# Moving the low halves of the expert weights, the next scan and the exponential table in a fused RWKV and mixture-of-experts layer

**Profiler page.** The page is one execution under the profiler, slowest core; times in us unless marked ns, Lnnn a source line. Parts: engine busy times, 40 slices in busy tenths (PEclk is TensorE's granted clock), DMA queues, the critical chain, the costliest instruction groups (busy, mean ns, idle before and its releaser), DMA issues.

```text
span 365.2 us, 9176 instructions
## 1 busy us (share of the span) xinstructions
PE 314.2 (86%) x2796; PEld 238.5 (65%) x2796; DVE 298.8 (82%) x959; ACT 217.7 (60%) x414; POOL 179.5 (49%) x200
## 2 busy tenths in 40 slices
PE   2786999999998999997787989999999999996750
PEld 1252584775746757567464879999899999992320
DVE  2799999999899999999797659999787888870595
ACT  1606658577486674866824657777677777760053
POOL 0020114562644627436266657777777777773210
PEclk9955999999999999999998999999999999999695
DMA  7402002040220301201003337423533231112935
GB/s 214 146 0 86 3 29 90 8 118 22 59 89 6 108 32 58 87 0 39 24 24 101 87 87 165 109 68 97 138 87 97 66 92 51 41 36 69 351 100 173
DMA packets 30698, 29.72 MB, mean 81 GB/s; under 512 B 4524, under 2 KB 25261, under 8 KB 30528
## 3 DMA queue, kind: packets, MB, share of 16 engines
q1 hardware_dynamic: 26112, 20.66, 20.6%
q0 software_dynamic: 4544, 8.54, 7.0%
HBM read 17.34 MB, written 12.75 MB: 82 GB/s over the span
## 4 chain that ended last, share of the span: by engine, by line
PE 40%; DVE 39%; issue 6%; ACT 5%; POOL 4%; DMA 4%; DVEq 0%; SPq 0%; POOLq 0%; ACTq 0%
PE ps L550 14%; PE ps L532 14%; DVE inverse L868 4%; DVE state L846 3%; DVE state L837 3%; PE ps L517 3%; DVE state L818 2%; POOL ap_ L1385 2%; DMA xt<-in_xT 2%; ACT x L670 2%; PE ps L445 2%; PE ps L615 2%; PE ps L436 2%; DVE bst L923 2%; POOL num L1391 2%
## 5 line engine op out<-in xcount | busy, mean ns | idle before, releaser
L1441 POOL DMA_INDIRECT routed_y<-ys,unit_id x78 | 81.3, 1043 | 26.8 <-issue 25.3
L445 PEld LDWEIGHTS ps<-sh_raw,hid 128*128 128x128 f32 x512 | 65.3, 192 | 16.1 <-ACT hid L691 6.4
L1409 POOL DMA_INDIRECT sorted_x<-rows,slot x64 | 66.9, 1045 | 17.9 <-issue 15.8
L445 PE MATMUL ps<-sh_raw,hid 128*128 128x128 f32 x512 | 68.0, 278 | 5.0 <-ACT hid L691 5.0
L691 ACT ACTIVATE hid<-ps 128x512 f32<-128x512 f32 x64 | 37.5, 597 | 37.2 <-PE ps L436 37.1
L550 PE MATMUL ps<-rt_w,relu 128*128 x936 | 59.1, 219 | 0.2
L532 PE MATMUL ps<-ux,rt_w 128*128 128x256 f16 x468 | 57.5, 273 | 0.0
L550 PEld LDWEIGHTS ps<-rt_w,relu 128*128 128x128 f16 x936 | 55.6, 98 | 1.6 <-issue 0.5
L1302 DVE SCALAR_TENSOR_TENSOR relu<-hid,relu 128x512 f16<-128x512 f32 x78 | 54.4, 698 | 2.7
L436 PE MATMUL ps<-x1t,sh_w 128*128 128x512 f16 x192 | 51.8, 386 | 0.0
L532 PEld LDWEIGHTS ps<-ux,rt_w 128*128 x468 | 44.0, 98 | 5.1
(11 more groups left out here) (167 smaller groups left out, 466.4 us busy)
## 6 DMA issues: line engine op xcount, KB each, us to landing
xs<-sorted_x SPq DMA_DIRECT2D x39, 132.0 KB
rt_w<-routed_y SPq DMA_DIRECT2D x8, 512.0 KB, 7.4
xt<-in_xT SPq DMA_DIRECT2D x8, 256.5 KB, 3.2
stage<-in_w_rt SPq DMA_DIRECT2D x8, 256.0 KB, 2.8
raw_proj<-in_w_rt SPq DMA_DIRECT2D x8, 256.0 KB, 3.4
out<-base SPq DMA_DIRECT2D x8, 256.0 KB, 2.3
routed_y<-ys,unit_id POOLq DMA_INDIRECT x78, 2.4
sorted_x<-pad SPq DMA_DIRECT2D x9, 132.0 KB
```

The source lines that it names most:

```text
L445: mm = nc.tensor.matmul(Y[:, t * C:(t + 1) * C], HID[f % 4][:, t * P:(t + 1) * P], sh_raw[:, 1, f * P:(f + 1) * P], start=(f == 0 and t == ...
L1409: g_.indirect_dma_start(sorted_x, bass.IndirectOffsetOnAxis(ap=slot[c.par][:, k, t:t + 1].bitcast(U32), axis=0), rows[c.par][:, t, :], Non ...
L1441: g_.indirect_dma_start(routed_y, bass.IndirectOffsetOnAxis(ap=unit_id[:, n % MR, k:k + 1].bitcast(U32), axis=0), ys[n % YR][:, k, :], Non ...
```

**Timings so far.**

| what | us |
| --- | --- |
| time, median of 3 | 368.21 (366.81 to 368.26) |
| the profiled execution, time / span | 367.03 / 365.2 |
| TensorE (PE) busy | 314.2 (86%) |
| VectorE (DVE) busy | 298.8 (82%) |
| ScalarE (ACT) busy | 217.7 (60%) |
| GpSimd (POOL) busy | 179.5 (49%) |
| chain that ended last, share of the span | PE 40%, DVE 39%, issue 6%, ACT 5% |
| 75 to 110 us (middle chunks): PE / DVE / ACT busy of 35.0 | 32.69 / 32.65 / 25.39 |
| 200 to 220 us (last step, first units): PE / DVE / ACT busy of 20.0 | 18.91 / 12.45 / 11.85 |
| 230 to 340 us (units): PE / DVE / ACT busy of 110.0 | 104.28 / 84.72 / 72.07 |

**Task.**

```python
def layer(x):                                   # x: (4, 1024, 128), 4096 tokens
    xx = shift_one_token(x)
    k, v, r = (mix(x, xx, m) @ W.T for m, W in ((mk, W_key), (mv, W_value), (mr, W_receptance)))
    for t in range(T):                          # per channel; o is the running maximum
        no = max(o, u + k[t]);   A, B = exp(o - no), exp(u + k[t] - no)
        y[t] = (A * p + B * v[t]) / (A * q + B)
        no2 = max(w + o, k[t]);  A2, B2 = exp(w + o - no2), exp(k[t] - no2)
        p, q, o = A2 * p + B2 * v[t], A2 * q + B2, no2
    x = layernorm(x + (sigmoid(r) * y) @ W_output.T)
    shared = sum(gelu(x @ Wfc_sh[n].T) @ Wproj_sh[n].T for n in range(2))
    top = top_2(sigmoid(x @ centroids.T + bias))         # of 8 experts, weights by softmax
    routed = sum(weight[e] * (gelu(x @ Wfc_r[e].T) @ Wproj_r[e].T) for e in top)
    return layernorm(x + shared + routed)
```

**Patch.**

- The low halves of the weights are no longer made one expert's first half in each chunk's step and the second halves in the last step: all eight experts, both halves each, are made in the last step, six ahead of the router's choice and two behind it. For this the staged float32 weights of all experts are kept, in one pool with the low halves, and each chunk loads its expert's weights in one transfer, without a wait for VectorE.
- ScalarE writes an expert's high half in one instruction of 1024 columns in place of two of 512.
- TensorE issues the K product for chunk k before the last two shared projections of the step, and VectorE runs the running-maximum scan of chunk k ahead of the split of the rows, where the low half was; the next step begins with the differences alone. Where there is no q (the first step), the K product stays last and the scan follows the split.
- ScalarE runs an eighth of the state exponential, and with it the load of the exponential table, ahead of the normalised tiles; the rest and the other exponential follow the tiles, and the copy of the turned tiles comes behind both.
- In the last step TensorE runs the first product of unit 0 behind the seventh shared projection instead of behind the fourth first product of the shared experts.

```diff
@@ -104,9 +104,11 @@
         cent_raw = sb("cent_raw", [P, E])
         cent_w = sb("cent_w", [P, 2, E], F16)
         bias_row = sb("bias_row", [P, TILES * E])
-        stage = [sb(f"stage{i}", [P, FF]) for i in range(2)]
-        raw_proj = sb("raw_proj", [P, E, FF])
-        rt_w = sb("rt_w", [P, E, 2, 2 * FF], F16)
+        rt_h = sb("rt_h", [P, E, 2 * FF], F16)
+        pool_w = sb("pool_w", [P, E * 2 * FF + FF])
+        stage = pool_w[:, FF:FF + E * 2 * FF].rearrange("p (e n) -> p e n", n=2 * FF)
+        rt_l = pool_w[:, 0:E * 2 * FF].bitcast(F16).rearrange("p (e n) -> p e n", n=4 * FF)[:, :, 0:2 * FF]
+        rt_w = [rt_h, rt_l]
 
         xt = [sb(f"xt{i}", [P, CH + 1]) for i in range(2)]
         state = [sb(f"state{i}", [P, 3, CH + 1]) for i in range(2)]
...
@@ -326,11 +327,8 @@
                     sp.wait_ge(att_ready, c.n - 1)
                 src = xT[:, bass.ds(c.half, 1), c.par * CH:c.par * CH + CH + 1]
                 sp.dma_start(xt[c.par][:, :], src.rearrange("p a n -> p (a n)")).then_inc(xt_in[c.par], 16)
-                if not first:
-                    sp.wait_ge(w_low, c.n - 1)
-                w = w_rt[bass.ds(c.n, 1), :, :].rearrange("a p n -> (a p) n")
-                sp.dma_start(stage[c.par][:, :], w[:, 0:FF]).then_inc(stage_in[c.par], 16)
-                sp.dma_start(raw_proj[:, bass.ds(c.n, 1), :].rearrange("p a n -> p (a n)"), w[:, FF:2 * FF]).then_inc(stage_in[c.par], 16)
+                sp.dma_start(stage[:, bass.ds(c.n, 1), :].rearrange("p a n -> p (a n)"),
+                             w_rt[bass.ds(c.n, 1), :, :].rearrange("a p n -> (a p) n")).then_inc(stage_in[c.par], 16)
 
             sp.dma_start(att_raw[:, :, :], w_att).then_inc(att_in, 16)
             sp.dma_start(vec[:, :], vecs).then_inc(att_in, 16)
@@ -469,12 +467,14 @@
                         mix_x(n, 1, V, v_ready)
                     if f == 5 and c is not None:
                         attend_out(c)
+                    if f == SF - 1 and q is not None and k is not None:
+                        mix_k(k)
                     if q is not None:
                         if f > 0:
                             shared_proj(q, f - 1)
                         if f == 5 and c is not None:
                             rank(q)
-                if k is not None:
+                if q is None:
                     mix_k(k)
                 if c is not None:
                     turn(c)
@@ -496,14 +496,14 @@
                 shared_fc(q, 2)
                 shared_proj(q, 1)
                 shared_fc(q, 3)
-                pe.wait_ge(w_low, E)
-                unit_fc(0, first)
                 for f in range(2, SF - 1):
                     shared_proj(q, f)
                     if f + 2 < SF:
                         shared_fc(q, f + 2)
                     if f == 4:
                         rank(q)
+                pe.wait_ge(w_low, E)
+                unit_fc(0, first)
                 unit_turn(1)
                 shared_proj(q, SF - 1)
                 return words, first
...
@@ -643,9 +641,11 @@
                 act.wait_ge(first_relu, d + 1)
                 act.wait_ge(relu_done, d + 1)
 
-            def exps_state():
-
-                nc.scalar.activation(expd[:, :, 0, :], relu[:, :, 0, :], ACT.Exp, scale=-1.0).then_inc(exp_state, 1)
+            def exps_state(part=slice(0, CH)):
+
+                ins = nc.scalar.activation(expd[:, :, 0, part], relu[:, :, 0, part], ACT.Exp, scale=-1.0)
+                if part.stop == CH:
+                    ins.then_inc(exp_state, 1)
 
             def exps_out():
 
@@ -658,11 +658,10 @@
 
             def high_weights(c):
 
-                act.wait_ge(stage_in[c.par], c.half * 32 + 32)
-                high = rt_w[:, bass.ds(c.n, 1), 0, :].rearrange("p a n -> p (a n)")
-                raw = raw_proj[:, bass.ds(c.n, 1), :].rearrange("p a n -> p (a n)")
-                nc.scalar.activation(high[:, 0:FF], stage[c.par][:, :], ACT.Copy, scale=SW).then_inc(w_high, 1)
-                nc.scalar.activation(high[:, FF:2 * FF], raw, ACT.Copy, scale=SW).then_inc(w_high, 1)
+                act.wait_ge(stage_in[c.par], c.half * 16 + 16)
+                high, raw = (x[:, bass.ds(c.n, 1), :].rearrange("p a n -> p (a n)") for x in (rt_h, stage))
+                nc.scalar.activation(high, raw,
+                                     ACT.Copy, scale=SW).then_inc(w_high, 1)
 
             def normalise(c):
                 act.wait_ge(norm_done, c.n * 2 + 2)
@@ -735,15 +734,16 @@
                         weigh(q)
                     if q is not None:
                         shared_gelu(q, SF - 2 + s)
+                if n is not None:
+                    act.wait_ge(relu_done, n.n * 2 + 2)
+                    exps_state(slice(0, CH // 8))
                 if c is not None:
                     normalise(c)
                 if n is not None:
-                    act.wait_ge(relu_done, n.n * 2 + 2)
-                    exps_state()
+                    exps_state(slice(CH // 8, CH))
+                    exps_out()
                 if c is not None:
                     copy_turned(c)
-                if n is not None:
-                    exps_out()
                 if n is not None:
                     gates(n)
 
@@ -809,6 +809,11 @@
 
             def scan_max(c):
 
+                scan_k(c)
+                differences(c)
+
+            def scan_k(c):
+
                 S = state[c.par]
                 if c.par == 1:
                     dve.wait_ge(o_done, c.n)
@@ -816,6 +821,10 @@
                     dve.wait_ge(carried, c.half + 1)
                 dve.wait_ge(k_ready, c.n + 1)
                 v.tensor_tensor_scan(S[:, 0, 1:CH + 1], w_row[:, :], K, S[:, 0, 0:1], ALU.add, ALU.max).then_inc(o_done, 1)
+
+            def differences(c):
+
+                S = state[c.par]
                 dve.wait_ge(o_done, c.n + 1)
                 v.scalar_tensor_tensor(out=diff[:, 0, :], in0=S[:, 0, 0:CH], scalar=neg_w[:, 0:1], in1=K,
                                        op0=ALU.add, op1=ALU.subtract).then_inc(diff_done, 1)
@@ -936,17 +945,13 @@
                     v.scalar_tensor_tensor(out=rows_h[c.par][:, half, C:2 * C], in0=x, scalar=SX, in1=rows_h[c.par][:, half, 0:C],
                                            op0=ALU.mult, op1=ALU.subtract).then_inc(rows_done, 1)
 
-            def low_weights(c):
-
-                high, low = (rt_w[:, bass.ds(c.n, 1), s, :].rearrange("p a n -> p (a n)") for s in range(2))
-                dve.wait_ge(w_high, c.n * 2 + 2)
-                v.scalar_tensor_tensor(out=low[:, 0:FF], in0=stage[c.par][:, :], scalar=SW, in1=high[:, 0:FF],
+            def low_weights(e):
+
+                dve.wait_ge(w_high, e + 1)
+                if e > 0:
+                    dve.wait_ge(w_low, e)
+                v.scalar_tensor_tensor(out=rt_l[:, e, :], in0=stage[:, e, :], scalar=SW, in1=rt_h[:, e, :],
                                        op0=ALU.mult, op1=ALU.subtract).then_inc(w_low, 1)
-
-            def low_proj(a, b):
-
-                v.scalar_tensor_tensor(out=rt_w[:, a:b, 1, FF:2 * FF], in0=raw_proj[:, a:b, :], scalar=SW, in1=rt_w[:, a:b, 0, FF:2 * FF],
-                                       op0=ALU.mult, op1=ALU.subtract).then_inc(proj_low, 1)
 
             def take_logits(c):
                 dve.wait_ge(logit_ready, c.n + 1)
@@ -1038,10 +1043,10 @@
                                        scalar=0.5, in1=x1[c.par][:, :, :],
                                        op0=ALU.mult, op1=ALU.add).then_inc(base_done, 1)
 
-            def step(c, q, n):
+            def step(c, q, n, k):
                 if n is not None and q is not None:
                     dve.wait_ge(relu_done, n.n * 2)
-                    scan_max(n)
+                    differences(n)
                 if c is not None:
                     values_state(c)
                 if c is LAST1:
@@ -1053,8 +1058,8 @@
                 if q is not None:
                     take_logits(q)
                 if c is None:
-                    for e in range(0, 6, 2):
-                        low_proj(e, e + 2)
+                    for e in range(6):
+                        low_weights(e)
                 if c is LAST1:
                     early(2)
                 if c is not None:
@@ -1095,9 +1100,11 @@
                     top_floats(q)
                     one_hots(q)
                     either(q)
+                if q is not None:
                     gaps(q)
                 if c is None:
-                    low_proj(6, 8)
+                    for e in range(6, E):
+                        low_weights(e)
                 if n is not None and q is None:
                     scan_max(n)
                 steps = slot_steps(q) if q is not None else []
@@ -1111,13 +1118,16 @@
                     low_shared()
                 if q is not None:
                     mix_rows(q)
+                if c is not None:
+                    if q is not None and k is not None:
```

(25 more changed lines are left out.)

**After the run.** Run time went up by 0.6%.

The changed kernel took 369.41 us (median of 10 runs, 367.92 to 371.32), the kernel before 367.94 us (10 runs, 366.81 to 368.26): a ratio of 1.006, 95% interval 1.004 to 1.0079. Ratios are taken over the fast executions of both kernels, not from the two medians, whose quotient is 1.004. So the kernel is slower by 0.4 to 0.6%, 1.5 us by the medians and 2.2 by the ratio. Later runs gave 367.16 and 367.18 us for the kernel before, so kernels of different runs are compared by their ratios.

What follows compares the result with a forecast made beforehand. The prediction took the cycle through VectorE and TensorE, both about 93% busy, to bound middle steps and TensorE the last; about +0.3 us in the chunks and 1.3 in the last step gave +1.6, 369.6 us, range 366.2 to 372.2.

Steps and rivals of the forecast that it cites:

- Taking the low half out of the middle steps: Middle steps: removing VectorE's small half (0.69 us) frees nothing by itself, since it stood in the wait for the tiles.
- Scan, K and table together: Middle steps, five times: moving scan, K product and exponential table changes each step by between -0.1 and +0.3 us.
- VectorE's wait for K: Middle steps: K comes at about 125.2, when VectorE has been idle for 0.8 us ahead of the scan.
- the row split: Middle steps: the split of the rows starts near 126.6 instead of 125.2, behind the tiles and the moved scan.
- what the moved scan saves: Middle steps: the scan no longer stands behind the row split, which saves its length, 1.27 us.
- The weight transfer may delay the tokens: Each step, slower case: weights issued right behind the tokens delay them, K comes 0.5 us later, total about 372 us.
- The last step: Last step: TensorE idles about 1.1 us, unit 0's product stands later, units start about 1.3 us later, never regained.
- The eight larger low halves: Last step: at most about 1.4 us each by 0.69 for half the columns, mostly fitting into VectorE's waits.
- The step that has no K: The step with no K left: it gets some 0.3 us shorter.
- The strongest other way: Faster case: K earlier or tile wait longer, five or six steps each lose 0.6 us of VectorE's time; about 366.0 us.

**Why the time was right and its reasons only in part.**

**The main cause is the weight transfer, which lost its wait.** Before, each expert's weights were fetched only after VectorE had freed a buffer, about 5 us behind the tokens; in the changed kernel they are fetched 0.6 us behind them, beside the tokens and the rows that GpSimd scatters to DRAM. The kernel before with this one thing changed took 368.91 us against 367.18, a ratio of 1.0056 (1.0037 to 1.0076), next to 1.006 (1.004 to 1.0079) for the whole change. The changed kernel with the transfer held until K is made took 365.26 us against 367.16, 0.9959 (0.9933 to 0.9985). The clock does not explain this: among the executions with a mean granted clock of 0.966 to 0.971, the changed kernel took 367.92 to 368.84 us (three of them) and 363.96 to 365.77 with the transfer held (seven), 3.3 us apart by the means, 2.5 when the 0.8 us between the two sets' kernels before is taken off. The cost comes by two ways. Where the K product is early, as in the changed kernel, it waits for the tokens, which take 3.9 us to land instead of 3.2 (medians of eight), and VectorE waits for K: 4.80 us in five steps, 3.04 with the transfer held. Where K is late, as in the kernel before, VectorE then waits for the scatter of an earlier chunk, whose last two parts took 4.5 and 4.7 us to land beside the transfer, 3.4 and 2.7 with it held (read with scan, table and K in their old places).

The Trainium skill, page "DMA: Bandwidth & Descriptors", section "Issuing engines are not separate DMA queues", states that transfers issued from different engines run on the same 16 DMA engines and interleave. The traces agree: the scatters are issued by GpSimd and the weights by SyncE, and the landing of a scatter issued beside the weights went from 2.7 to 4.7 us.

**The prediction's sum, point by point.** It gave 369.6 us, some 1.6 over the kernel before; 1.5 was measured by the medians, 2.2 by the ratio. (For the chunks its own terms, at their centre, add up to +0.2; it took +0.3.)

- *Taking the low half out of the middle steps frees nothing, as it stood in the wait for the tiles.* Right. With scan, table and K back and the transfer held, VectorE simply waited 0.72 or 0.81 us for the tiles in the place of the 0.69 us low half, and the five middle steps took 115.75 us against 115.60.
- *Scan, K and table together change a middle step by -0.1 to +0.3 us.* The net was inside, +0.08 (116.01 less 115.60, over five), but it was two larger terms of opposite sign. With the transfer held, the move itself brought 0.31 us a step (115.75 to 114.22 in five). Mis-sized was VectorE's wait for K, put at 0.8 us: with the transfer held it was 0.61 on average (3.04 over five), and in the changed kernel 0.96. With it the row split was put too late: it was predicted 1.4 us later, and with the transfer held it came 1.07 later, counted from the statistics; what the moved scan saves behind it was predicted at its own length, 1.27, and measured at 1.48; 0.10 was lost again further on (means of five steps, against the kernel with scan, table and K back and the transfer held).
- *The weight transfer may delay the tokens; then K is half a microsecond later in each step and the time 372 us.* This was told as a side case and kept out of the sum, and there the prediction failed: it happens, and it is the main cause. At the scan the delay was 0.98, 0.52 and 0.27 us in three of the five steps and none in the two others, 0.35 a step instead of 0.5; over the whole time the early transfer cost 2.1 us by the ratio in the kernel before (1.0056), and 3.7 us in the changed kernel (from 0.9959 to 1.006), where the profiles with and without it also differ by a fall of the clock, told below. That the transfer reaches the scatter as well was not foreseen.
- *The last step costs about 1.3 us, as the product of unit 0 had filled TensorE's wait for the gelu, and nothing behind it gives this back.* The mechanism is seen in the traces, the cost in the whole time is not. TensorE's new wait was 1.09 us, 1.1 had been predicted. From the statistics of the last chunk to unit 2, among traces with TensorE at full clock, the old order took 24.50 us (one trace) and the new one 25.99 to 26.00 (three): 1.5. But with scan, table and K back and the transfer held, so that the last step was what remained of the change, the kernel took 367.39 us against 367.18, a ratio of 1.0009 (0.9989 to 1.0029): 0.3 us, and 1.1 at most. With the product put back early the changed kernel came to 368.81 us against 367.16, a ratio of 1.003 (1.0006 to 1.0054), which overlaps the 1.006 of the whole change. Whether the units behind give a part back is open; from unit 2 to the end the five traces with the late product took 147.98 to 149.34 us, the three with the early one 148.87 to 149.14. In the pair of profiles the cost hides, since the one of the kernel before ran the start of this step at a granted clock of 0.55, and the one of the changed kernel at 1.00.
- *The eight larger low halves fit mostly into VectorE's waits in the last step.* Right for the path to the units: they took 7.86 us for six and 2.55 for two, 1.3 each (at most 1.4 had been predicted), and VectorE still waited 1.76 us for the last shared projection behind them (2.44 before).
- *The step that has no K gains 0.3 us.* With the transfer held it took 23.80 us against 24.01, so 0.2. In the profile of the changed kernel it took 25.47, because TensorE's clock fell there (below).
- *The strongest other way: K comes earlier, or the wait for the tiles is longer, and the time is 366.0 us.* This is nearly what the change gives without the early transfer, 365.26 us (366.4 by its ratio to the kernel before), and the first half of the reason holds: K came earlier.

So the likeliest time was met by luck: in the middle steps a loss that was left out (the transfer, 1.79 us in five steps) and a gain that was underrated (the moved scan, 1.53) nearly cancelled. In the profile of the changed kernel, an execution 1.4 us above the median, the largest single piece of the loss is one that the prediction did not have: 1.46 us in the step without K (25.47 against 24.01), where the clock fell. That the late tiles make the loss is excluded: with the table back behind the tiles the kernel took 371.16 us, a ratio of 1.0094 (1.0066 to 1.0121).

The table load took 1.28 us wherever it stood. The Trainium skill, page "ScalarE: Activation LUTs", section "What ACT_TABLE_LOAD costs", gives about 1283 ns for the load and a drain of about 1380 ns with it; here the load agrees, but no drain of that length is to be seen: the load at 124.86 followed a gelu that ended at 124.84, and the exponential began at 126.15.

**What to carry to other kernels.**

A wait that guards a buffer also spaces the transfers: when more buffers make it needless, decide anew when the transfer starts, and hold it behind whatever the next step needs first, here K. When a change moves several things, sum each one for itself against the same rows; a small net of two larger terms looks like "no effect" and hides a gain that one wait would have kept. Work that fills an engine's wait can cost its full length elsewhere: moving the 1.47 us product out of a wait made its stretch 1.5 us longer at full clock, though the whole time did not show it (1.0009).

**What the runs showed of the hardware that was not expected.**

Between 170 and 210 us TensorE's granted clock fell from its full level (2.4 GHz) to half (1.2 GHz) for one or two short stretches in seven of the eight traces, and which stretches these were differed. In the changed kernel it fell behind the 2.65 us wait for the rows in the step without K, as the view by stretches shows (length, busy times of each engine, then mean granted clock, DMA share, GB/s):

```profile
173.00:175.00 2.00, 0.00 (x0) 0.00 (x0) 1.33 (x5) 2.00 (x6) 1.53 (x2) 1.00 0.10 34
175.00:177.50 2.50, 2.39 (x10) 1.43 (x11) 2.36 (x9) 2.02 (x3) 1.93 (x2) 0.57 0.16 54
```

With the transfer held the same engine waited the same 2.65 us in the same place and went on at full clock:

```profile
172.50:175.00 2.50, 2.50 (x24) 1.45 (x25) 2.22 (x8) 1.93 (x3) 1.93 (x2) 1.00 0.16 54
```

The receptance product took 1.08 us for its first pair there, 2.02 in the changed kernel, and the step 23.80 instead of 25.47. What decides whether the clock falls behind such a wait stays open. The spread of the times goes with it: over the ten runs of the changed kernel the mean granted clock went from 0.945 to 0.971, and the slowest run, 371.32 us, was the one at 0.945.
